# A two-block attention and expert kernel: image 0's router joined, a wait dropped, norms moved to GpSimd, dummy matmuls added

## The diff under test

Four things. (1) For image 0 the router's steps `moe.tr0/tr1` (transposes of one tile each, 64 rows) and `moe.lg0/lg1` (logits of one half) become `moe.pairs` (four transposes of two tiles at once, by `transposes`, one copy of 128 rows) and `moe.both` (four matmuls against `gate_pair`, which holds the centred gate weights of both halves block by block with zeros between, and one scaling). Image 1 keeps its halves. (2) The last row sums (`f2.rs1` of image 1) no longer wait for `out_copied`; that wait came with `WARM` entries of zero dummies for `f2.rs1` and `f2.out1`, where `f2.out1` keeps a wait of its own. (3) Image 1's two block-2 norms are made by GpSimd alone, which takes the shift and the tiles away from VectorE and ScalarE. (4) 16 dummy matmuls are put in front of `r1a` of image 0, and the dummies before the gates' transposes go from 20 to 30.

```diff
--- before.py
+++ after.py
@@ -104,11 +104,10 @@
     ("f1.out", 1): 508, ("l1.stat", 1): 564, ("m2b", 0): 608, ("r2b", 0): 610, ("l1.norm", 1): 610,
     ("p2.tr", 1): 641, ("p2.qa", 1): 673, ("p2.qb", 1): 674, ("f2.rs0", 0): 710, ("m2a", 1): 740, ("r2a", 1): 740,
     ("f2.out0", 0): 740, ("f2.rs1", 0): 785, ("l2.stat0", 0): 794, ("m2b", 1): 833, ("l2.norm0", 0): 833,
-    ("r2b", 1): 834, ("f2.out1", 0): 834, ("l2.stat1", 0): 882, ("moe.tr0", 0): 882, ("l2.norm1", 0): 898,
-    ("moe.lg0", 0): 898, ("f2.rs0", 1): 913, ("f2.out0", 1): 929, ("moe.tr1", 0): 930, ("moe.lg1", 0): 945,
-    ("l2.stat0", 1): 975, ("moe.tr0", 1): 979, ("f2.rs1", 1): 983, ("f2.out1", 1): 986, ("moe.lg0", 1): 995,
-    ("moe.tr1", 1): 998, ("l2.stat1", 1): 1000, ("moe.lg1", 1): 1001, ("l2.norm0", 1): 1002, ("moe.tn0", 1): 1003,
-    ("moe.tn1", 1): 1005, ("l2.norm1", 1): 1015,
+    ("r2b", 1): 834, ("f2.out1", 0): 834, ("l2.stat1", 0): 882, ("l2.norm1", 0): 898, ("f2.rs0", 1): 913,
+    ("f2.out0", 1): 929, ("moe.pairs", 0): 930, ("moe.both", 0): 945, ("l2.stat0", 1): 975, ("moe.tr0", 1): 979,
+    ("f2.rs1", 1): 983, ("f2.out1", 1): 986, ("moe.lg0", 1): 995, ("moe.tr1", 1): 998, ("l2.stat1", 1): 1000,
+    ("moe.lg1", 1): 1001, ("l2.norm0", 1): 1002, ("moe.tn0", 1): 1003, ("moe.tn1", 1): 1005, ("l2.norm1", 1): 1015,
 }
 
 
@@ -116,19 +115,19 @@
     "pe": {
         ("p1.proj2", 1): 1, ("w", 1): 2, ("w", 0): 1, ("p1.proj3", 1): 2, ("r1b", 0): 3, ("r1b", 1): -3,
         ("f1.out", 0): -1, ("p2.qb", 0): 2, ("r2a", 0): 3, ("f1.out", 1): -2, ("p2.qa", 1): 16, ("p2.qb", 1): 31,
-        ("r2a", 1): 4, ("f2.out0", 0): -28, ("f2.out1", 0): -1, ("moe.tr0", 0): -1, ("f2.out0", 1): -32,
+        ("r2a", 1): 4, ("f2.out0", 0): -28, ("f2.out1", 0): -1, ("f2.out0", 1): -32,
     },
     "act": {
-        ("p1.proj3", 1): -4, ("r2a", 0): -2, ("r2a", 1): -2, ("l2.norm0", 0): -16, ("moe.tr0", 0): -1,
-        ("l2.norm1", 0): -1, ("moe.tr1", 0): -1, ("moe.tr0", 1): 11, ("moe.tn0", 1): 5, ("moe.tn1", 1): 5,
+        ("p1.proj3", 1): -4, ("r2a", 0): -2, ("r2a", 1): -2, ("l2.norm0", 0): -16, ("l2.norm1", 0): -1,
+        ("moe.pairs", 0): -1, ("moe.tr0", 1): 11, ("moe.tn0", 1): 5, ("moe.tn1", 1): 5,
     },
     "dve": {
         ("p1.proj2", 1): 2, ("p1.proj3", 1): 103, ("r1a", 1): 3, ("r1b", 1): 9, ("f1.rs", 0): 17, ("f1.out", 0): 38,
         ("l1.norm", 0): 22, ("p2.tr", 0): 27, ("p2.qa", 0): 1, ("p2.qb", 0): 30, ("f1.out", 1): 4, ("r2b", 0): 5,
         ("l1.norm", 1): 21, ("p2.tr", 1): 33, ("p2.qa", 1): 32, ("p2.qb", 1): 32, ("f2.out0", 0): 7,
         ("f2.rs1", 0): 27, ("l2.norm0", 0): 2, ("r2b", 1): 14, ("f2.out1", 0): 26, ("l2.norm1", 0): 13,
-        ("moe.lg0", 0): 20, ("f2.rs0", 1): 14, ("f2.out0", 1): 27, ("moe.lg1", 0): 5, ("f2.rs1", 1): 6,
-        ("f2.out1", 1): 8, ("moe.lg0", 1): 6, ("moe.lg1", 1): 4, ("moe.tn0", 1): 5, ("moe.tn1", 1): 5,
+        ("f2.rs0", 1): 14, ("f2.out0", 1): 27, ("moe.both", 0): 5, ("f2.rs1", 1): 6, ("f2.out1", 1): 8,
+        ("moe.lg0", 1): 6, ("moe.lg1", 1): 4, ("moe.tn0", 1): 5, ("moe.tn1", 1): 5,
     },
     "pool": {
         ("l1.stat", 0): 25, ("l1.norm", 0): 17, ("l1.stat", 1): 46, ("l1.norm", 1): 19, ("l2.stat0", 0): 21,
@@ -172,21 +171,23 @@
 HIDDEN_SLOT = 1000
 
 WARM = {
-    "start": 36, "project": 23, ("f2.rs1", 1): 0, ("f2.out1", 1): 0, "turn": 20, "hidden": 0, "sums": 13,
+    "start": 36, "project": 23, "turn": 30, "hidden": 0, "sums": 13,
 }
 
+EARLY_FILL = 16
+
 FILL = {53: 14}
 
 ROWS_BY_VECTOR = [("r1b", 0), ("r2b", 0), ("r2b", 1), ("r1a", 1), ("r1b", 1)]
 
 ACT_NORMS = {
-    ("l1.norm", 0): 1, ("l1.norm", 1): 3, ("l2.norm0", 0): 2, ("l2.norm1", 0): 1, ("l2.norm0", 1): 2,
+    ("l1.norm", 0): 1, ("l1.norm", 1): 3, ("l2.norm0", 0): 2, ("l2.norm1", 0): 1, ("l2.norm0", 1): 0,
     ("l2.norm1", 1): 0,
 }
-BY_POOL = ("l2.norm1", B - 1)
+BY_POOL = [("l2.norm0", B - 1), ("l2.norm1", B - 1)]
 
 POOL_NORMS = {
-    ("l1.norm", 0): 1, ("l1.norm", 1): 1, ("l2.norm0", 0): 1, ("l2.norm1", 0): 0, ("l2.norm0", 1): 1,
+    ("l1.norm", 0): 1, ("l1.norm", 1): 1, ("l2.norm0", 0): 1, ("l2.norm1", 0): 0, ("l2.norm0", 1): 4,
     ("l2.norm1", 1): 4,
 }
 
@@ -222,7 +223,7 @@
 
 def half_of(name):
 
-    return (name[:-1], int(name[-1])) if name[:2] in ("f2", "l2") or name[:3] == "moe" else (name, None)
+    return (name[:-1], int(name[-1])) if name[:2] in ("f2", "l2") or name[:5] in ("moe.t", "moe.l") else (name, None)
 
 
 def phase_index(s, n, a):
@@ -265,7 +266,7 @@
     def side(name, n):
         stem = half_of(name)[0]
         for step in STEPS.get(stem, []):
-            if (name, n) != BY_POOL or step == "vp":
+            if (name, n) not in BY_POOL or step == "vp":
                 inc(chain_of(name), (name, n, step))
 
     def piece(s, n, p):
@@ -412,7 +413,7 @@
     b2_sb = sb("b2_sb", [P, C])
     w1_sb = sb("w1_sb", [P, PAIRS, R, HID])
     w2_sb = sb("w2_sb", [P, E, 2, C])
-    gate_centred = sb("gate_centred", [P, E])
+    gate_pair = sb("gate_pair", [P, 2, E])
     by_token = sb("by_token", [P, NT, P])
     gate_b_neg = sb("gate_b_neg", [P, 1])
     ut = sb("ut", [P, HALF])
@@ -531,11 +532,12 @@
 
     def set_of(n, a):
 
-        return 2 * n + a + 1
+        return 1 if n == 0 else 2 + a
 
     def logits_of(n, a):
 
-        return (maxima_in[:, NM - 1, :] if (n, a) != (1, 1) else scores[:, 0, :])[:, 0:NJ * E]
+        bank, width = (maxima_in[:, NM - 1, :], NT * E) if n == 0 else ((maxima_in[:, NM - 1, :], scores[:, 0, :])[a], NJ * E)
+        return bank[:, 0:width]
 
     def image_columns(ap, b):
 
@@ -784,27 +786,38 @@
                 step("mm")
                 pe.wait_ge(weights_loaded, 16)
                 pe.matmul(fin_ps[:, 0:E], ones_f[first, :], const("gate_t", first), start=True, stop=True).then_inc(fin_step, 1)
+            elif name == "moe.pairs":
+
+                pe.wait_ge(maxima_taken, done("maxima_taken", 2, B - 1, len(PIECES_2) - 1))
+                pe.wait_ge(fin_step, done("fin_step", "f2.out1", n, "t"))
+                transposes(maxima_in[:, 0, :], t2[n]).then_inc(raw_turned, 1)
+            elif name == "moe.both":
+
+                pe.wait_ge(raw_copied, set_of(n, None))
+                pe.wait_ge(fin_step, done("fin_step", "gc", 0, "gc"))
+                for j in range(NJ):
+                    mm = pe.matmul(logits_of(n, None)[:, j * 2 * E:(j + 1) * 2 * E], ut[:, j * P:(j + 1) * P],
+                                   gate_pair[:, :, :].rearrange("c a e -> c (a e)"), start=True, stop=True)
+                mm.then_inc(logits_made, 1)
             elif stem == "moe.tr":
 
                 pe.wait_ge(maxima_taken, done("maxima_taken", 2, B - 1, len(PIECES_2) - 1))
                 pe.wait_ge(fin_step, done("fin_step", f"f2.out{a}", n, "t"))
-                if n:
-                    pe.wait_ge(raw_copied, set_of(n - 1, a))
+                pe.wait_ge(raw_copied, set_of(n - 1, a))
                 for j in range(NJ):
                     mm = pe.transpose(maxima_in[0:C, a, j * P:(j + 1) * P], t2[n][:, 2 * j + a, :], ident_f)
                 mm.then_inc(raw_turned, 1)
             elif stem == "moe.lg":
 
                 pe.wait_ge(raw_copied, set_of(n, a))
-                pe.wait_ge(fin_step, done("fin_step", "gc", 0, "gc"))
-                if (n, a) == (1, 1):
+                if a:
                     pe.wait_ge(exp_done, done("exp_done", len(PHASES) - 1, len(UNITS[-1]) - 1))
-                elif n or a:
+                else:
                     pe.wait_ge(logits_scaled, set_of(n, a) - 1)
                 part = (first, second)[a]
                 for j in range(NJ):
                     mm = pe.matmul(logits_of(n, a)[:, j * E:(j + 1) * E], ut[part, j * P:(j + 1) * P],
-                                   gate_centred[part, :], start=True, stop=True)
+                                   gate_pair[part, a, :], start=True, stop=True)
                 mm.then_inc(logits_made, 1)
             elif stem == "moe.tn":
 
@@ -942,6 +955,9 @@
                 biases(1)
         pe.wait_ge(masks_loaded, 16)
         pe.wait_ge(const_step, 2)
+        pe.wait_ge(proj_low[0], low_count(0, 2))
+        for _ in range(EARLY_FILL):
+            pe.matmul(proj_ps[:, 0:P], warm[:, :], warm[:, :], start=True, stop=True)
         side("r1a", 0)
         project_1(1, 0)
         project_1(1, 1)
@@ -956,10 +972,6 @@
             for p in pieces(slot):
                 piece(*p)
             for name, n in sides("pe", slot):
-                if (name, n) in WARM:
-
-                    pe.wait_ge(out_copied, len(PHASES))
-                    keep_warm((name, n))
                 side(name, n)
             if slot in FILL:
                 fill(FILL[slot], slot)
@@ -976,7 +988,7 @@
             mm.then_inc(gates_turned, 1)
 
         pe.wait_ge(experts_loaded, 64)
-        pe.wait_ge(norm_step, done("norm_step", *BY_POOL, "vp"))
+        pe.wait_ge(norm_step, done("norm_step", *BY_POOL[-1], "vp"))
         pe.wait_ge(expert_step, done("expert_step", "e.top", 0, "diag"))
```

(31 more changed lines are left out.)

## The computation

```python
def reference(x, ...):                    # x: 16 x 32 x 32 x 64, float32
    x = _L0_conv_ref(x, ...)              # group norm, q/k/v, softmax attention over 1024 tokens, wo, + x
    t = _to_tokens(x)                     # 16 x 1024 x 64
    t = t + _L1_attn_ref(_ln_t(t), ...)   # layer norm, causal attention
    t = t + _L1_ffn_ref(_ln_t(t), ...)    # layer norm, expert layer
    return _from_tokens(t, x)

def _L1_ffn_ref(x, gate_w, gate_b, weight1, weight2):   # E=32 experts, K=8 tokens each
    logits = jnp.einsum('bsd,ed->bse', x, gate_w) + gate_b
    probs = jax.nn.softmax(logits, axis=1)              # over the tokens
    vals, idx = jax.lax.top_k(probs.transpose(0, 2, 1), K)
    ...                                                 # gather the tokens, weight, pool
    h = gelu(pooled @ weight1);  out = h @ weight2      # with bias rows
    ...                                                 # scatter-add back to the tokens
```

## Baseline

| | before |
|---|---|
| median of 3 runs | 153.71 us (153.66 to 154.48) |
| the profiled execution | 154.59 us, span 152.8 us on core 7 |
| spans of the 8 cores | 149.8 to 152.8 us |
| mean granted TensorE clock of the cores | 0.932 to 0.966 |
| busy on the slowest core | TensorE 88%, VectorE 65%, ScalarE 44%, GpSimd 35% |
| chain that ended last | TensorE 65%, VectorE 14%, ScalarE 7%, issue 4%, DMA 4%, GpSimd 2% |

### Profiler output for the unedited kernel

The page is one execution under the profiler, slowest core; times in us unless marked ns, Lnnn a source line. Parts: engine busy times, 40 slices in busy tenths (PEclk is TensorE's granted clock), DMA queues, the critical chain, the costliest instruction groups (busy, mean ns, idle before and its releaser), DMA issues.

```text
span 152.8 us, 2752 instructions; the slowest of 8 cores (149.8 to 152.8 us)
## 1 busy us (share of the span) xinstructions
PE 135.1 (88%) x978; PEld 85.1 (56%) x978; DVE 99.3 (65%) x288; ACT 67.5 (44%) x134; POOL 54.1 (35%) x55
## 2 busy tenths in 40 slices
PE   7399848989999998999999987998999988878991
PEld 7396426755445263243565443664568557777690
DVE  0466996899999428864678953679764476764021
ACT  1626514534534145368453478435545341542200
POOL 6035730033543910737770320191442217700000
PEclk9999995699999999999999999999999999758999
DMA  3799993000000000000000000000000000000004
GB/s 97 174 293 283 313 270 135 0 0 0 0 0 4 0 2 0 0 0 0 4 0 0 2 0 0 4 2 0 4 0 0 0 4 0 2 0 0 4 6 137
DMA packets 3344, 6.66 MB, mean 44 GB/s; under 512 B 762, under 2 KB 2554, under 8 KB 3074
## 3 DMA queue, kind: packets, MB, share of 16 engines
q1 hardware_dynamic: 2178, 5.77, 12.7%
q10 hardware_dynamic: 1152, 0.71, 1.9%
HBM read 5.95 MB, written 0.52 MB: 42 GB/s over the span
## 4 chain that ended last, share of the span: by engine, by line
PE 65%; DVE 14%; ACT 7%; issue 4%; DMA 4%; POOL 2%; ACTq 0%; DVEq 0%; POOLq 0%
PE values_out L888 16%; PE scores L867 10%; PE maxima_in L841 8%; PE scores L869 7%; DVE maxima L1457 5%; DMA masks_f<-in_shape_masks 4%; ACT probs L1124 4%; PE proj_ps L779 3%; PE values_out L895 2%; PE fin_ps L757 2%; PE fin_ps L820 1%; PE maxima_in L987 1%; DVE queries_lo L1449 1%; PE maxima_in L806 1%; PE proj_ps L1015 1%
## 5 line engine op out<-in xcount | busy, mean ns | idle before, releaser
L1124 ACT ACTIVATE probs<-scores 128x512 f32<-128x512 f32 (+3 forms) x62 | 31.2, 517 | 35.5 <-PE scores L869 32.7
L1457 DVE TENSOR_REDUCE maxima<-maxima_in 128x1 f32<-128x512 f32 (+3 forms) x62 | 34.2, 580 | 7.5 <-PE maxima_in L841 6.9
L867 PE MATMUL scores<-queries_lo,keys_hi 72*128 72x512 f32 (+3 forms) x62 | 27.0, 435 | 2.5 <-ACT probs L1124 1.3
L586 POOL TENSOR_TENSOR prob_sum<-prob_sum,probs 128x1024 f32<-128x1024 f32 (+2 forms) x11 | 22.2, 2022 | 18.8 <-ACT probs L1124 9.6
L841 PE MATMUL maxima_in<-keys,queries 128*128 128x512 f32 (+3 forms) x62 | 23.8, 421 | 1.2 <-DVE maxima L1457 0.6
L869 PE MATMUL scores<-queries,keys 128*128 128x512 f32 (+3 forms) x62 | 23.2, 374 | 0.0
L867 PEld LDWEIGHTS scores<-queries_lo,keys_hi 72*128 72x128 f32 x62 | 12.4, 200 | 14.2 <-ACT probs L1124 9.3
L1207 POOL TENSOR_TENSOR ln_rstd<-ln_var,minus_half 128x4 f32<-128x4 f32 (+1 forms) x6 | 8.4, 1408 | 25.0 <-DVE ln_var L1398 25.0
L888 PE MATMUL values_out<-probs,x_sb 128*64 128x512 f32 x64 | 17.0, 616 | 0.2
L841 PEld LDWEIGHTS maxima_in<-keys,queries 128*128 128x128 f32 x62 | 12.0, 203 | 8.1 <-issue 5.5
L869 PEld LDWEIGHTS scores<-queries,keys 128*128 128x128 f32 x62 | 12.4, 200 | 0.8
(11 more groups left out here) (209 smaller groups left out, 213.2 us busy)
## 6 DMA issues: line engine op xcount, KB each, us to landing
w_sb<-in_w SPq DMA_DIRECT2D x2, 2048.0 KB, 16.1
xt<-in_x_t SPq DMA_DIRECT2D x2, 256.0 KB, 4.8
x_sb<-in_x SPq DMA_DIRECT2D x2, 256.0 KB, 7.7
out<-t_all SPq DMA_DIRECT2D x5, 64.0 KB, 1.7
out<-t_all ACTq DMA_DIRECT2D x3, 64.0 KB, 1.8
channel_consts<-in_by_channel ACTq DMA_DIRECT2D x1, 176.5 KB, 7.6
masks_f<-in_shape_masks ACTq DMA_DIRECT2D x2, 64.0 KB, 7.3
masks_f<-in_shape_masks ACTq DMA_DIRECT2D x1, 128.0 KB, 8.8
```

Of the source, the lines that this page charges most:

```text
L586: ins = ops.tensor_tensor(view(total[:, :]), view(base[:, :]), view(new), ALU.add)
L867: pe.matmul(bank, keys_hi[s][n][:, key_cols(t)], queries_lo[s][n][:, columns], start=not masked, stop=False, skip_group_check=masked)
L1124: nc.scalar.activation(probs[:, i % NP, lo:hi], scores[:, (PHASE_START[d] // GRAIN + u) % NST, 0:hi - lo], ACT.Exp, scale=SCALE).then_inc( ...
L1457: V.reduce_max(maxima[s][:, c, h:h + 1], maxima_in[:, p % NM, 0:w * P], AX.X).then_inc(maxima_taken, 1)
```

## A guess before measuring

TensorE was taken to bound most of the kernel, at half clock after the first maxima, with a serial chain through all engines at the end. Savings of 1.3, 1.0 and 0.8 us gave 153.7 - 3.1 = 150.6 us, range 149.2 to 152.6.

## On the chip

The kernel now needs 0.68% less time.

Over 15 executions each, beside one another, the changed kernel took 153.28 us in the median (152.32 to 154.21) and the kernel before 154.26 us (153.03 to 155.17, and one of 167.55). The ratio is 0.9932, with a 95% interval of 0.9906 to 0.9958: 0.7% less time, about 1.05 us, where 3.1 us had been forecast. The ratio leaves out executions in which one half of the chip ran longer at a lower clock or which were far above the fastest, so it is not quite the quotient of the two medians.

The account below looks back on a forecast made before the run.

Parts of the forecast that it names:

- The router: Image 0's router: transposes and logits on the chain of waits go from 2.9 us to about 1.4 us; 1.0 us counted.
- The end's chain: At the end: output projection 0.5 us earlier, shift and norm off VectorE another 0.3 us; 0.8 us counted.
- GpSimd's eight tiles: At the end: eight tiles take GpSimd 4.5 us, ending at about 134.5 us, before they are needed at 137.
- The early dummies: Early part: sixteen dummies fit TensorE's idle time and hold the clock until VectorE bounds; 1.3 us counted.
- the clock holds: Early part: the condition that the dummies hold TensorE's clock, for the 1.3 us; two chances in three.
- Ten more dummies ahead of the gates' transposes: At the end: they cost about 1.2 us at half clock, nearly all inside the wait for the gates.
- The base: Whole kernel: the time before the change, 153.7 us, from which the forecast subtracted 3.1 us.

## Afterwards

### Why the forecast of 3.1 us less was too high

Two steps of the forecast failed. The 16 dummy matmuls ahead of the first transposed maxima were to save 1.3 us, read off the slowest core; on the core that is timed nothing of it can be measured (0.9984 with the dummies alone). And the chain behind the last scores was to keep its 0.8 us: it was saved, and 0.6 us of it was given back by a load of instructions among the last stores, for which the forecast had no term. The 1.0 us for the joined router came.

**The main cause of what was measured.** The kernel became 0.7% faster (ratio 0.9932, 0.9906 to 0.9958), and image 0's joined router carries most of that: alone it gives 0.9945 (0.9914 to 0.9975), and between the last two copies of the values the time fell from 11.45 to 10.52 us on every core. The other parts gave nothing that could be measured: the changed end alone (the dropped wait and the norms on GpSimd) 1.0013 (0.9981 to 1.0044), the early dummies alone 0.9984 (0.9935 to 1.0032), and the whole change without them 0.9925 (0.9892 to 0.9958).

**The router: right.** The step was that 2.9 us of transposes and logits on TensorE's chain become about 1.4 us, of which 1.0 us stays as gain. Measured: one set of 0.66 and 1.10 us, 1.8 us together, in place of two, and 0.93 us less in the stretch.

**The end's chain: right, and then lost.** The step was 0.8 us less, by the last row sums beside ScalarE's copy and the norms off VectorE. On cores where TensorE's clock falls at the same place, from the last copy of the values to the replacement of the top 8 it was 9.22 us before and 8.29 us with only the wait dropped and the norms moved; where the clock falls sooner the saving was 0.7 to 1.0 us. GpSimd's eight tiles took 4.60 us and were ready at 132.67 us, before the pooling that reads them at 135.59 us; that step was right too.

**What the forecast left out: the load of instructions.** ScalarE's program became shorter, 191 instructions for 195, and its last load of about 8 KB of instructions (queue q14) moved from 2 us ahead of the last sums to 3.8 to 4.3 us behind their start, among the stores. The last 18 packets of the stores (9 of the 144 of each of two stores) then start only when the load's packet has ended, and SyncE waits for all stores to land before the program ends: with four fills added on VectorE, which leave the load late, one core's load ended at 150.01 us and those packets came within 0.01 us of it, 1.6 us behind all others. From the last sums to the end of the span it took 5.92 us in the median of the cores, 5.35 us before. With four tiny copies added early on ScalarE and nothing else changed, the load is back in its place, this stretch takes 5.21 to 5.35 us, and the kernel takes 0.9885 (0.9857 to 0.9913) of before, where the same kernel without the copies has 0.9932. The 0.9885 are 1.8 us less than before, as much as the forecast's terms for the router and the end together. Four fills on VectorE instead don't do it: 0.9952. That is shown. Why the packet took from 0.3 to 2.2 us is open. The Trainium skill, "Runtime: NRT & Kernel Launch", Terms, has it that an engine's instruction memory is refilled in blocks of 16 KiB. The Trainium skill, "CRC Debugging", Comparing the Two Runs, names queue 14 for such refills. The traces agree on the queue, with six transfers on q14 in a span, but those are of about 8 KB each, and here the measurement decides.

**The early dummies: mis-sized, and put on the wrong core.** The step was 1.3 us, with two chances in three that the clock holds. In the profiled execution three of eight cores did hold it through this part (the clock was 1.00 from 20 to 28 us). There the first scores started 0.2 to 0.3 us sooner after the first maxima (9.34 to 9.50 us for 9.68), and from there to the first copy of the values it took 29.04 us instead of 29.58: 0.9 us at best, as VectorE was already busy for 1.97 of 2 us at half clock and 2.00 at full clock. The other five show half clock somewhere between 16 and 26 us. From the first maxima to the first copy of the values seven cores took 38.4 to 39.0 us, where six of the kernel before took 39.2 to 39.3 us; the eighth, which was the slowest, took 39.6 us. So most cores gained, and not the one that is timed. On a core whose clock had fallen before the dummies came, they took 1.93 us instead of 1.05 us: where it was at half from 9 to 26 us the first scores came 11.50 us behind the first maxima with dummies and 11.3 us without, and where it was at half from 8 to 15 and from 18 to 25 us it was 10.28 against 10.30 us. A core of one of these two kinds was the slowest in the profiled executions of the whole change, of the change without early dummies, of the router alone, of the end alone and of the variant with fills on VectorE, though not in those of the kernel before and of the variant with copies on ScalarE; and the slowest is what is timed. The slowest cores of these five had a mean granted clock of 0.921 to 0.944, and in 11 of the 15 executions of the changed kernel the slowest core had 0.921 to 0.932. One chance for "the clock holds" was the wrong form of the question: it is drawn anew on each core.

The Trainium skill, "TensorE: Matmul & The Clock Gate", Part 1, says that the gate's window runs free and isn't reset by a kernel's start. The traces agree: in one execution of the kernel before, the first fall comes anywhere from 9.1 to 22.9 us on the eight cores.

**Ten more dummies ahead of the gates' transposes: nearly as forecast.** The step was that their 1.2 us lie nearly all inside a wait. On two of eight cores they ran into the gates at half clock: the gates' transposes started 2.37 and 2.46 us behind the replacement of the top 8, 2.14 us on the others. One of the two was the slowest core: 0.3 us.

**The base.** 153.71 us was the median of three executions; over fifteen it is 154.26 us. That is another 0.5 us by which the forecast of 150.6 us was low.

Put together for a slow core, as an estimate from these rows: 0.93 us (router) and 0.93 us (end's chain) saved, 0.57 us given back behind the last sums (median of the cores), 0 to 0.3 us for the late dummies and 0 to 0.2 us for the early ones: 0.8 to 1.3 us, against 1.05 us measured.

### What to carry to other kernels

Ask of any step that depends on TensorE's clock what it does on the core that is worst off, since the slowest core is timed; dummies issued where the clock has already fallen cost twice their time on just that core. When a change takes a few instructions from an engine, compare the instruction queues' transfers in both traces, near the end above all: one that slid in among the last stores can take back what the shorter chain saved, as the last store lands later, and a few idle instructions early in that engine's program can move it out again. Compare stages at the same state of the clock, core by core, before a saving on the chain is called lost.

### What the runs showed of the hardware that was not expected

A load of 8 KB of instructions cost 0.6 us in the median, and up to 2.0 us on a core (7.37 us against 5.35 from the last sums to the end of the span), though it is one packet beside 1,152 of the stores: at least 18 packets of the stores started only when it had ended (4.60 us behind the start of the last sums on one core, 6.08 us on another), with the rest done by 4.5 us. ScalarE's three store issues, from the first's start to the third's end, took 1.50 to 1.54 us with the load late and 1.34 to 1.36 us with it early.

How different the eight cores of one execution are in TensorE's clock: with the same program, three cores had it full from 20 to 28 us in the whole change, and five had stretches at half between 16 and 26 us. In the kernel before, the stretch at half lasted 17.1 us on one core (9.1 to 26.2 us) and 6.8 us on the other seven.
